# Mixture layers: weights fetched during the stage in front, and the preparation of half the experts placed among the steps

### What does this kernel compute?

```python
def _L1_ffn_ref(x, router_ln_scale, router_ln_bias, router_w, router_b, expert_ln_scale, expert_ln_bias, w1, b1, w2, b2):
    E, H, K = 8, 512, 2            # experts, hidden width, experts kept per token
    xf = x.reshape(-1, D)
    logits = _ln(xf, router_ln_scale, router_ln_bias) @ router_w.T + router_b
    probs = jax.nn.softmax(logits, axis=-1)
    topw, topi = jax.lax.top_k(probs, K)
    topw = topw / jnp.sum(topw, axis=-1, keepdims=True)
    gates = jnp.zeros((T, E), xf.dtype).at[jnp.arange(T)[:, None], topi].set(topw)
    def expert(ls, lb, W1, B1, W2, B2):
        h = jax.nn.gelu(_ln(xf, ls, lb) @ W1.T + B1, approximate=False)
        return h @ W2.T + B2
    ys = jax.vmap(expert)(expert_ln_scale, expert_ln_bias, w1, b1, w2, b2)
    return jnp.einsum('te,etd->td', gates, ys).reshape(orig_shape)
x = x + _L1_ffn_ref(_layernorm(x, axis=-1), ...)      # all tokens go through all experts
```

### Which lines change?

The raw weights, scales, biases and router weights are now tiles that outlive the stage in front, and are asked for by that stage (kernel attention, and the recurrent one), behind its own loads. W1's high part comes directly from a scaling activation on ScalarE, its low part from one fused multiply and subtract on VectorE (before: scale in place on ScalarE, then a cast and a subtract on VectorE). The shift is folded, and W1 and W2 are split, for expert groups 0 and 1 in the prologue and for groups 2 and 3 within the first steps. The gates of sequence 0 after the exponential (VectorE, turn, store) are also computed within the first steps. Each stage and the mixture layer behind it now have one clean-up instead of two.

```diff
-def kernel_attention_stage(core, w):
+def kernel_attention_stage(core, w, ahead):
...
                 sp.dma_start(wo[:], w["o"].rearrange("(t p) d -> p t d", p=P)).then_inc(weight_in[3], 16)
+                ahead.load(sp)
...
+    def load(self, sp):
...
+        for g in range(self.GROUPS):
+            experts, chunks = self.rows(g)
+            sp.dma_start(self.w1[:, experts, :], w["w1"][experts].rearrange("e d n -> d e n")).then_inc(
+                self.w1_in[g], 16)
+            sp.dma_start(self.w2[:, chunks, :],
+                         w["w2"][experts].rearrange("e (c p) d -> p (e c) d", p=P)).then_inc(self.w2_in[g], 16)
...
                 for g in range(GROUPS):
+                    if g == 2:
+
+                        front.on_gpsimd(pool, 1)
                     pool.wait_ge(w2_cut, g + 1)
...
+                def rest_w1(e):
+
+
+                    dve.wait_ge(w1_cut, e + 1)
+                    dve.scalar_tensor_tensor(w1[1][:, e, :], raw.w1[:, e, :], raw.scale[:, e:e + 1],
+                                             w1[0][:, e, :].bitcast(F32), ALU.mult, ALU.subtract).then_inc(w1_rest_cut, 1)
...
+                dve.wait_ge(raw.small_in, 64)
+                for e in range(PER):
+                    rest_w1(e)
                 route(0, 12)
+                for t in (25, 26, 29, 30):
+                    route(0, t)
+                for g in range(2):
+                    fold_b1(g)
+                for e in range(PER, 2 * PER):
+                    rest_w1(e)
                 dve.wait_ge(prep_mm, 1)
...
-                for t in range(13, 49):
+                for t in (33, 34, 35):
                     route(0, t)
-                for g in range(GROUPS):
-                    high, low = (of_expert_group(tile, g, PER) for tile in mx.w1)
-                    dve.wait_ge(w1_scaled, PER * (g + 1))
-                    dve.tensor_copy(high, of_expert_group(mx.raw_w1, g, PER)).then_inc(w1_cut, 1)
-                    dve.wait_ge(w1_cut, 2 * g + 1)
-                    dve.tensor_tensor(low, of_expert_group(mx.raw_w1, g, PER), high.bitcast(F32),
-                                      ALU.subtract).then_inc(w1_cut, 1)
-                    if g == 0:
-                        dve.wait_ge(folded, GROUPS)
-                        dve.tensor_tensor(mx.b1[:], bank[:, TURN, 0:E * HC], mx.raw_b1[:], ALU.add).then_inc(b1_done, 1)
-
+
+
+                gated_at = {max(8 + HC * q, (11, 13)[min(q, 1)]): q for q in range(TOTAL // HC - 2)}
                 for n in range(TOTAL):
                     cut_hidden(n)
...
+                    if n < 6:
+                        for t in ((40, 41), (42,), (43, 44), (45, 46), (47,), (48,))[n]:
+                            route(0, t)
+                    g, at = n // (PER * HC) + 2, n % (PER * HC)
+                    if g < GROUPS:
+                        if at == 6:
+                            fold_b1(g)
+                        if at in (6, 7):
+                            rest_w1(g * PER + at - 6)
...
+                def cut_w1(e):
+
+                    if e % PER == 0:
+                        act.wait_ge(raw.w1_in[e // PER], 16)
+                    act.activation(w1[0][:, e, :], raw.w1[:, e, :], ACT.Copy,
+                                   scale=raw.scale[:, e:e + 1]).then_inc(w1_cut, 1)
...
+                act.wait_ge(raw.small_in, 64)
+                for e in range(E):
+                    cut_w1(e)
                 for t in range(0, 25):
                     route(0, t)
-                scale_w1(0)
+                cut_w2(0)
+                cut_w2(1)
                 route(0, 38)
...
                     if n:
                         cut_high(n - 1)
+                    if n == 10:
+                        route(0, 54)
+                    g, at = n // (PER * HC) + 2, n % (PER * HC)
+                    if g < GROUPS and at == 5:
+                        cut_w2(g)
...
+                pe.wait_ge(raw.small_in, 64)
+                fold_shift(0)
                 pe.wait_ge(widened, 2)
...
+                fold_shift(1)
                 for t in range(0, 29):
                     route(0, t)
-                fold_shift(1)
-                route(0, 52)
-                for g in range(2, GROUPS):
-                    fold_shift(g)
                 for n in range(TOTAL):
                     to_hidden(n)
                     if n >= LAG:
                         to_output(n - LAG)
...
+                    if n == 9:
+                        route(0, 52)
+                    if n in (3, 11):
+
+                        fold_shift(2 + n // 8)
```

More of the change, by code:

```diff
@@ L1556, with __init__ @@
 ROUTER_EPS = 1e-6
-class Mixture:
+class MixtureWeights:
     GROUPS, PER = 4, EXPERTS // 4
[L1563 to L1566, removed]
+    def __init__(self, core, ctx, name, w):
+        core.stage = self.name = name
+        self.w = w
         sb = lambda n, shape, dtype=F32: core.sbuf(ctx, n, shape, dtype)
[L1568 to L1574, removed]
@@ new lines, in __init__, with rows @@
+        self.router_in, self.small_in = core.sem("router_in"), core.sem("small_in")
+        self.w1_in = [core.sem(f"w1_in{g}") for g in range(self.GROUPS)]
+        self.w2_in = [core.sem(f"w2_in{g}") for g in range(self.GROUPS)]
+    def rows(self, g):
+        return slice(g * self.PER, (g + 1) * self.PER), slice(g * self.PER * HC, (g + 1) * self.PER * HC)
+    def load(self, sp):
+        w = self.w
+        for tile, name in ((self.router_w, "router_w"), (self.router_scale, "router_scale"),
+                           (self.router_shift, "router_shift")):
+            sp.dma_start(tile[:], w[name]).then_inc(self.router_in, 16)
+        sp.dma_start(self.router_b[:], w["router_b"].partition_broadcast(P)).then_inc(self.router_in, 16)
+        for tile, name in ((self.scale, "scale"), (self.shift, "shift"), (self.b1, "b1"), (self.b2, "b2")):
+            sp.dma_start(tile[:], w[name]).then_inc(self.small_in, 16)
+        for g in range(self.GROUPS):
[4 more added lines that the diff above has]
+                         w["w2"][experts].rearrange("e (c p) d -> p (e c) d", p=P)).then_inc(self.w2_in[g], 16)
@@ L1588, in mixture_layer @@
     with ExitStack() as ctx:
-        mx = Mixture(core, ctx, name)
-        GROUPS, PER = mx.GROUPS, mx.PER
-        core.stage = mx.name + "_r"
+        GROUPS, PER = raw.GROUPS, raw.PER
+        core.stage = name
+        w1 = [core.sbuf(ctx, f"w1_{part}", [P, E, HIDDEN], F32R) for part in ("high", "low")]
+        w2 = [core.sbuf(ctx, f"w2_{part}", [P, E * HC, D], F32R) for part in ("high", "low")]
+        b1 = core.sbuf(ctx, "b1_folded", [P, E * HC])
+        x_parts = [core.sbuf(ctx, f"x_{part}", [P, T], F32R) for part in ("high0", "low0", "high1", "low1")]
+        gates_dram = nc.dram_tensor(f"{name}_gates_t", [E, B * T], F32, kind="Internal").ap()
+        core.stage = name + "_r"
         s_ = core.sem
-        w_in, small_in, mask_made, prep, prep_mm, widened = (
-            s_("w_in"), s_("small_in"), s_("mask_made"), s_("prep"), s_("prep_mm"), s_("widened"))
+        mask_made, prep, prep_mm, widened = s_("mask_made"), s_("prep"), s_("prep_mm"), s_("widened")
         routed, steps, exped, gates_turned, gates_copied, gates_out, kept, gates_made = (
@@ L1618, in mixture_layer @@
         gates, gates_rows = sb("gates", [P, E, TILES]), sb("gates_rows", [E * TILES, P])
[L1619 to L1620 removed]
+        core.stage = name + "_e"
         gate = sb("gate", [P, GATES, BANK])
@@ L1679, in _ @@
                 for g in range(GROUPS):
+                    if g == 2:
+                        front.on_gpsimd(pool, 1)
                     pool.wait_ge(w2_cut, g + 1)
-                    pool.tensor_tensor(of_expert_group(mx.w2[1], g, PER * HC), of_expert_group(raw_w2, g, PER * HC),
-                                       of_expert_group(mx.w2[0], g, PER * HC).bitcast(F32),
+                    rows = raw.rows(g)[1]
+                    pool.tensor_tensor(w2[1][:, rows, :], raw.w2[:, rows, :], w2[0][:, rows, :].bitcast(F32),
                                        ALU.subtract).then_inc(w2_rest_cut, 1)
-                for b in range(1, B):
+                for b in range(2, B):
                     front.on_gpsimd(pool, b)
@@ L1715, in route @@
                         dve.wait_ge(kept, b * 4 + 2 * c + 1)
-                        high, low = (mx.x_parts[b % 2 * 2 + k][:, c * BANK:(c + 1) * BANK] for k in range(2))
+                        high, low = (x_parts[b % 2 * 2 + k][:, c * BANK:(c + 1) * BANK] for k in range(2))
                         dve.tensor_tensor(low, front.h_t[:, c * BANK:(c + 1) * BANK], high.bitcast(F32),
@@ L1783, in gated_part @@
                     dst = total[:, c % 2, :] if e == 0 else part[:]
-                    dve.scalar_tensor_tensor(dst, bank[:, OUT + q % 2, :], mx.b2[:, e:e + 1], gate[:, e % GATES, :],
+                    dve.scalar_tensor_tensor(dst, bank[:, OUT + q % 2, :], raw.b2[:, e:e + 1], gate[:, e % GATES, :],
```

(50 more changed lines are left out.)

80 lines of the change are left out of this document (29 added, 51 removed).

### Where does the old version spend its time?

The page is one execution under the profiler, slowest core; times in us unless marked ns, Lnnn a source line. Parts: engine busy times, 40 slices in busy tenths (PEclk is TensorE's granted clock), DMA queues, the critical chain, the costliest instruction groups (busy, mean ns, idle before and its releaser), DMA issues. The chain is left out here.

```text
span 3164.3 us, 53194 instructions
## 1 busy us (share of the span) xinstructions
PE 2853.7 (90%) x19734; PEld 1646.9 (52%) x19734; DVE 2438.1 (77%) x3759; ACT 2219.3 (70%) x3896; POOL 187.9 (6%) x398
## 2 busy tenths in 40 slices
PE   7869999879999999869999899799997777799999
PEld 4644444423333333343444566688885454578887
DVE  6678999599999999577999354677776677677777
ACT  2357888759999999757888532488885444378887
POOL 0030000300000000020000200100000000010000
PEclk9969999979999999968999899799998888889999
DMA  1043220130100000042220100311110000111111
GB/s 29 1 128 64 42 42 2 33 83 22 22 22 22 22 22 12 7 142 46 42 42 2 29 1 1 78 48 44 48 47 12 1 0 0 54 41 53 53 51 47
DMA packets 76902, 115.24 MB, mean 36 GB/s; under 512 B 13904, under 2 KB 38512, under 8 KB 76656
## 3 DMA queue, kind: packets, MB, share of 16 engines
q1 hardware_dynamic: 76656, 111.99, 14.4%
HBM read 85.73 MB, written 25.43 MB: 35 GB/s over the span
## 5 line engine op out<-in xcount | busy, mean ns | idle before, releaser
L842 DVE TENSOR_REDUCE nested_a_halves<-banks 128x2 f32<-128x1024 f32 x512 | 613.1, 1222 | 74.0 <-PE banks L934 70.8
L889 ACT ACTIVATE nested_a_p<-banks 128x512 f32<-128x512 f32 x1024 | 552.8, 598 | 114.6 <-PE banks L964 90.3
L842 DVE TENSOR_REDUCE wide_a_halves<-banks 128x2 f32<-128x1024 f32 x512 | 593.9, 1218 | 33.3 <-PE banks L934 32.2
L889 ACT ACTIVATE wide_a_p<-banks 128x512 f32<-128x512 f32 x1024 | 554.3, 598 | 45.6 <-PE banks L964 34.2
L1771 DVE TENSOR_TENSOR mix_e_h_low<-mix_e_h,mix_e_h_high 128x512 fp32r<-128x512 f32 x512 | 349.9, 689 | 173.7 <-ACT mix_e_h_high L1877 165.7
L1894 ACT ACTIVATE mix_e_h<-banks,mix_b_folded 128x512 f32<-128x512 f32 x512 | 353.6, 691 | 102.3 <-PE banks L1948 101.8
L977 PE MATMUL banks<-nested_a_p,nested_values 128*32 128x256 f32 x4096 | 328.5, 400 | 0.0
L977 PE MATMUL banks<-wide_a_p,wide_values 128*32 128x256 f32 x4096 | 322.0, 392 | 0.0
L1877 ACT ACTIVATE mix_e_h_high<-mix_e_h 128x512 fp32r<-128x512 f32 x512 | 319.5, 624 | 0.0
L934 PE MATMUL banks<-nested_k_stack,nested_q_stack 48*128 48x512 f32 x1024 | 273.3, 529 | 41.7 <-DMA nested_q_stack<-nested_q_parts 21.9
L964 PE MATMUL banks<-nested_q_stack,nested_k_stack 50*128 50x512 f32 x1024 | 252.6, 423 | 11.1 <-ACT nested_a_p L889 10.3
(11 more groups left out here) (364 smaller groups left out, 4069.8 us busy)
## 6 DMA issues: line engine op xcount, KB each, us to landing
mix_e_gate<-mix_gates_t SPq DMA_DIRECT2D x128, 256.0 KB, 3.1
nested_q_stack<-nested_q_parts SPq DMA_DIRECT2D x96, 128.0 KB
nested_q_parts<-nested_q_cut SPq DMA_DIRECT2D x16, 512.0 KB
nested_k_parts<-nested_k_cut SPq DMA_DIRECT2D x16, 512.0 KB
nested_k_stack<-nested_k_parts SPq DMA_DIRECT2D x32, 256.0 KB
wide_q_stack<-wide_q_parts SPq DMA_DIRECT2D x192, 32.0 KB
nested_k_stack<-nested_k_parts SPq DMA_DIRECT2D x32, 128.0 KB
mix_raw_w<-L_ffn_w_t SPq DMA_DIRECT2D x8, 512.0 KB, 8.1
```

The costliest lines, as they stand in the source:

```text
L842: dve.tensor_reduce(halves[:, half, i, 2 * a:2 * a + 2], bank[:, at:at + 2, :], AX, ALU.max).then_inc(maxed, 1)
L889: act.activation(p[:, kt % 4, j, :], bank[:, ST + n % RING, :], ACT.Exp, scale=scale).then_inc(probs, 1)
```

### How fast was the old version?

| what | us |
|---|---|
| median of three runs | 3162.61 |
| the profiled execution, its own time | 3166.37 |
| its span | 3164.3 |
| busy: TensorE / VectorE / ScalarE / GpSimd | 2853.7 / 2438.1 / 2219.3 / 187.9 |
| mean granted TensorE clock | 0.932 |
| first mixture layer: first load issued | at 1988.91 |
| first mixture layer: first hidden matmul | at 2021.94 |
| second mixture layer: first hidden matmul | at 2783.01 |
| second mixture layer: first output matmul | at 2792.97 |
| last output matmul | at 3157.3 |

### What was predicted before the run?

The prediction took TensorE to be waiting, not the limit, where the two mixture layers start. First output 19 us earlier, less costs given back, left about 12.5 us per layer, 25 for two: 3138 us, range 3127 to 3149.

### Did it help?

Change in run time: -0.68%.

Ten runs of each kernel, taken alternately, give a median of 3150.08 us (3136.11 to 3158.36) against 3169.39 us (3158.49 to 3181.96) for the kernel before. The ratio is 0.9932, with a 95% interval of 0.991 to 0.9954: 21.5 us faster, between 14.6 and 28.5. The two medians by themselves are 19.3 us apart, which lies inside that.

What follows compares the result with a forecast made beforehand.

Steps and rivals of the forecast that it cites:

- The first hidden matmul: Start of each mixture layer: predicted 14 to 16 us after the stage in front, where it had been 34.0 us.
- The loads: Weight loads issued one stage earlier: claimed to hide in the stages in front, so folding starts at once; no size given.
- six hidden steps and one fold between them: Between first hidden and first output matmul: about 11 us together, bringing the first output to about 25 us, 19 us earlier.
- The second moved fold: Fold moved from the prologue in among the steps: claimed to give back 2 to 3.6 us of the gain.
- the turn of the gates: TensorE's transpose of the gates, moved among the steps: claimed to cost 0.4 us and to wait for VectorE's ranking.
- The stalls: Among the first steps: VectorE's added work, operations stretched beside GpSimd, and the gates' store and load; 3 to 4 us.
- the way to a slower kernel: Lower clock over most of the first chunk: 31 us per layer, 3200 us total; slower by over 0.5% given 0.06.
- Nothing of that changes: Mixture layer steps from the first output matmul on: TensorE-bound at 1.44 us per step, claimed to stay the same.
- The net of 12.5 us per layer: Each mixture layer's start: first output 19 us earlier, less moved fold, turned gates and stalls; 25 us for two layers.

### Why the prediction came out as it did

The main cause of the gain: TensorE takes its instructions in order, and the mixture layers' first hidden matmul stood behind loads, all weight folding (matmuls of one column that multiply the LayerNorm shift into W1) and the ranking of the gates. With the weights asked for one stage earlier, and with half of the folding and the ranking moved in among the steps, the first hidden matmul starts 14.1 and 14.8 us after the stage in front instead of 34.0 and 33.9, and 14.0 and 10.7 us of that are left at the end of the first chunk. It takes the parts together. Measured over the start-ups of the two layers, each from the end of the stage in front to the end of the first chunk, both together saved 24.7 us, the new order of work with late loads 12.8, and early loads alone, with the clean-up between the stages that goes with them, 2.0. With the ranking alone put back in front 18.3 us were left, with all weight preparation put back 8.8.

The kernel is faster by 21.5 us (ratio 0.9932, 0.991 to 0.9954), where 25 were forecast. The forecast of 3138 us counted from a kernel before at 3162.61 us; from there the measured ratio gives 3141. The median of 3150.08 us belongs to runs beside which the kernel before took 3169.39.

Point by point:

- The first hidden matmul was put at 14 to 16 us. Measured: 14.1 and 14.8. The loads were said to hide in the stages in front, and these took 197.6 us instead of 197.5, and 350.3 as before.
- The forecast took six hidden steps and one fold between them as 11 us, by the lower clock throughout. This was mis-sized: they took 8.3 and 8.4 us, since the matmuls came 0.23 us apart instead of 0.43 from the end of the fourth hidden step on and the fold between took 1.84 us instead of 3.55. So the first output matmul came at 22.5 and 23.2 us, not at 25.
- The second moved fold was priced at 2 to 3.6 us, the turn of the gates at 0.4. Measured: 1.84 and 0.27 us. The range reached down to that, but the forecast gave no reason for it: moving folds into a stretch of full clock makes them shorter. The two take 3.7 us where they took 6.8, and the first fold, now right behind dense work, 2.4 us instead of 3.6 in the first layer.
- The stalls were put at 3 to 4 us per layer. They are 2.4 + 2.1 + 0.2 us in the first layer, 2.4 + 2.0 in the second: 0.7 and 0.4 us above that. The causes named in the forecast were right in part. In front of the first wait stood, beside the ranking, the next sequence's statistics, 2.3 us on VectorE, which it didn't name: with either of the two taken elsewhere, that wait was gone. The low parts of W1 come behind that wait. The way of the gates through a store and a load is in the second wait, but the turn of the gates itself did not wait for the ranking.
- Behind the first output matmul the lower clock appeared in the forecast only as the way to a slower kernel, with 31 us per layer. It did come there, in the second layer, after each of the two waits, but for seven or eight matmuls each time: 65.1 us from first output to first turn, with stretches of granted clock 0.83 and 0.96, against 62.6 us at 1.00 in the first layer. That is 2.5 us, which the sum left out, beside another 0.7 us in its prologue, where the first fold took 3.54 us, at the lower clock from its start, and not 2.37.
- "Nothing of that changes" was said of the steps. The seven other chunks take 311.1 us instead of 311.8 in each layer, and 311.0 or 311.1 in the six kernels of the experiments too, even in the one with early loads alone. The cause is open.
- The net of 12.5 us per layer was 14.0 and 10.7: near, and in part by luck, with two errors against each other. Up to the first output matmul the forecast was 2.5 and 1.8 us too careful; behind it 7.5 and 10.0 us were given back where it had about 6.5, since the waits and the clock behind them were priced too low.

What the forecast didn't see is how little the early loads do by themselves. The old order held the first fold 6.3 us back with the weights there: TensorE's first product waited for VectorE, VectorE for a mask, and the mask stood on GpSimd behind the normalisation. With the mask waited for where it is used and the fold put first, 2.0 us became 7.0. Of the 2.0 us some 1.3 are not the loads' but the saved clean-up's, 0.66 us in each layer, so that early loads by themselves were worth about 0.7 us in the old order (an estimate) and 11.9 in the new one.

VectorE's multiply and subtract for the low part of W1 took 5.48 us for two beside GpSimd's subtraction for W2, and 1.41 us for two away from it. The Trainium skill, SBUF — State Buffer, section "SBUF: two separate sides", describes one port pair that VectorE and GpSimd take in turn, each for a whole instruction, where VectorE's operation has two inputs in SBUF and GpSimd's reads SBUF. By that rule, the trace agrees: each of the two operations took 2.7 us, about one of GpSimd's (5.16 us for two).

Open: whether the two waits among the steps can be removed together. Moving the next sequence's statistics from step 2 to step 8 took one away and lengthened the other, from 2.1 to 3.5 us in the first layer and from 2.0 to 2.3 us in the second; an earlier turn and copy of the gates was not tried. Nor was the new way to W1's parts (scaling straight into the high part, one fused operation for the low part) measured by itself: it is in every kernel with the new order.

### What carries over to other kernels?

- Fetching ahead pays only as far as the first instruction of the waiting engine's stream needs nothing else. Ask what stands second in line: here it was a mask that was used 14 us later. The same loads were worth at most 2.0 us in one order and 11.9 us in another.
- Price moved work by the clock of the place it goes to. A fold of 3.55 us in a stop-and-go prologue took 1.84 us in the dense steps.
- A chain over several engines and a store with a load behind it (here ranking, turn, copy, store, load, product) sets when the first bank comes free; putting it among the steps needs enough slack there, and taking work away in front of it helps only up to its next fixed place.

### What did the runs show of the hardware?

A wait of TensorE among dense matmuls may or may not be followed by the lower clock. In the changed kernel a wait of 2.38 us was followed in the first layer by matmuls 0.23 us apart; in the second layer, after the same wait of 2.38 us, they came 0.43 us apart for 3.2 us:

```profile
2013.50 0.50 PE L2001 MATMUL banks<-mix_e_h_high,mix_w_high 128*128 128x512 f32 x1 [2.38 <-DVE mix_e_h_low L1781]
2013.83 0.39 PE L2001 MATMUL banks<-mix_e_h_low,mix_w_high 128*128 128x512 f32 x1
...
2760.63 0.79 PE L2001 MATMUL banks<-mix_e_h_high,mix_w_high 128*128 128x512 f32 x1 [2.38 <-DVE mix_e_h_low L1781]
2761.23 0.63 PE L2001 MATMUL banks<-mix_e_h_low,mix_w_high 128*128 128x512 f32 x1
```

These are the granted clock's levels of 2.4 and 1.2 GHz. The windows of the second layer, from the first output to the end of that wait, over the slow matmuls, and on to the turn:

```profile
2753.50:2760.60 7.10, 4.68 (x19) 3.19 (x18) 6.92 (x25) 7.10 (x14) 0.40 (x1) 0.99 0.00 0
2760.60:2770.00 9.40, 9.37 (x43) 7.83 (x44) 8.20 (x14) 4.54 (x10) 4.53 (x3) 0.83 0.04 11
2770.00:2818.60 48.60, 46.57 (x207) 37.65 (x206) 35.77 (x61) 38.91 (x64) 2.46 (x1) 0.96 0.22 64
```

The Trainium skill, TensorE: Matmul & The Clock Gate, section "What's actually happening", has the clock at its lower level by default and released by the engine's activity. By that rule the trace agrees, for the matmuls behind a wait in the second layer; that the same wait left the clock alone in the first shows that the price of a wait of this length is not fixed.

One clean-up in place of two shortened the way from the last add of the stage in front to VectorE's next operation from 0.98 us (1987.98 to 1988.96) to 0.32 us (1983.86 to 1984.18).
